# Work moved between the relu attention and the local attention of a two-layer attention kernel, and another order inside a local-attention unit

**Profile.** How to read it: one execution, slowest core, us unless ns; L and a number is a source line. 1 busy time by engine, 2 the same in 40 slices (tenths; PEclk the granted TensorE clock), 3 DMA queues, 4 the chain that set the end, 5 groups by cost and what they waited for, 6 DMA issues and landing times.

```text
span 715.6 us, 16394 instructions
## 1 busy us (share of the span) xinstructions
PE 671.9 (94%) x5784; PEld 544.3 (76%) x5784; DVE 482.8 (67%) x1110; ACT 403.4 (56%) x1490; POOL 258.8 (36%) x373
## 2 busy tenths in 40 slices
PE   4999999999999799999999999898899999999795
PEld 3878888788887466778787777887688788788674
DVE  4445544986644587678788777548778777877672
ACT  2326665222222457586777777658666656766751
POOL 1130000000001489767776776215445444423110
PEclk9999999999999999999999999999899999999999
DMA  9800200000000232333333333113655455545432
GB/s 251 330 2 1 60 1 6 1 1 1 1 0 16 63 88 69 89 83 87 98 84 82 83 94 91 45 38 120 189 171 188 159 160 168 161 139 162 134 114 63
DMA packets 66626, 66.09 MB, mean 92 GB/s; under 512 B 12368, under 2 KB 52400, under 8 KB 65904
## 3 DMA queue, kind: packets, MB, share of 16 engines
q1 hardware_dynamic: 58976, 44.78, 23.0%
q0 software_dynamic: 6224, 19.14, 7.6%
q10 hardware_dynamic: 1344, 1.11, 0.5%
HBM read 29.50 MB, written 18.61 MB: 67 GB/s over the span
## 4 chain that ended last, share of the span: by engine, by line
PE 80%; DVE 7%; ACT 3%; issue 3%; DVEq 2%; POOL 1%; DMA 1%; SPq 1%; POOLq 0%; ACTq 0%
PE ps L802 9%; PE ps L816 9%; PE ps L1107 7%; PE ps L854 7%; PE ps L1041 5%; PE ps L1082 5%; PE ps L1091 5%; PE ps L967 5%; PE ps L915 4%; PE ps L790 4%; PE ps L953 4%; PE ps L782 4%; PE ps L941 3%; PE ps L980 3%; ACT stage L1340 1%
## 5 line engine op out<-in xcount | busy, mean ns | idle before, releaser
L630 POOL TENSOR_TENSOR early<-stage 128x512 f32<-128x512 f32 x64 | 89.8, 1425 | 201.6 <-DVE stage L1674 192.8
L1340 ACT ACTIVATE stage<-ps,nmB 128x128 f32<-128x128 f32 x256 | 91.6, 387 | 49.9 <-DVE nmB L1770 49.9
L1408 ACT ACTIVATE early<-ps,nmC 128x128 f32<-128x128 f32 (+1 forms) x224 | 77.7, 361 | 56.9 <-DVE nmC L1846 56.7
L816 PE MATMUL ps<-stage 128*128 128x128 f32 (+2 forms) x448 | 86.0, 321 | 0.9 <-DVE sT L1664 0.7
L802 PE MATMUL ps<-stage,early 128*128 128x128 f32 (+2 forms) x448 | 86.7, 322 | 0.0
L802 PEld LDWEIGHTS ps<-stage,early 128*128 128x128 f32 x448 | 65.8, 192 | 25.5 <-issue 16.5
L816 PEld LDWEIGHTS ps<-stage 128*128 128x128 f32 x448 | 65.1, 191 | 11.3 <-issue 1.2
L854 PE MATMUL ps<-early 128*128 128x512 f32 x128 | 60.8, 596 | 0.0
L1274 ACT ACTIVATE stage<-ps 128x512 f32<-128x512 f32 x32 | 19.1, 597 | 72.7 <-PE ps L782 72.7
L1041 PEld LDWEIGHTS ps<-early,G 128*128 128x128 f32 x256 | 47.2, 192 | 14.8 <-ACT stage L1390 5.7
L1340 ACT ACTIVATION_READ_ACCUMULATOR stage<-ps,nmB 128x1 f32 x256 | 57.8, 226 | 0.0
(11 more groups left out here) (207 smaller groups left out, 1450.7 us busy)
## 6 DMA issues: line engine op xcount, KB each, us to landing
early<-early SPq DMA_DIRECT2D x256, 64.0 KB, 2.0
early<-prows SPq DMA_DIRECT2D x128, 64.0 KB, 2.2
prows<-stage POOLq DMA_DIRECT2D x24, 256.0 KB, 2.7
prows<-early POOLq DMA_DIRECT2D x24, 256.0 KB, 2.7
cos<-prows SPq DMA_DIRECT2D x64, 64.0 KB, 2.3
krows<-stage POOLq DMA_DIRECT2D x8, 320.0 KB, 2.7
stage<-krows SPq DMA_DIRECT2D x32, 80.0 KB, 2.6
x<-in_x SPq DMA_DIRECT2D x4, 256.0 KB, 7.1
```

What stands on the lines that cost most here:

```text
L630: pool.tensor_tensor(to, a, b, (ALU.subtract, ALU.add)[f]).then_inc(rot_in, 1)
L816: t = pe.matmul(ps[:, 3, q0:q1], vN[:, k % 2, m, :], simA[:, k % 2, s, at:at + q1 - q0], start=(h == 0 and s == 0 and m == 0), stop=(h == ...
L1340: t = act.activation(pB[:, u % 2, at, :], ps[:, 4 + h, i * P:(i + 1) * P], ACT.Exp, bias=nmB[:, u % 2, at:at + 1], accum_out=rsB[:, u % 2, ...
L1408: act.activation(pC[:, n % 2, hg, 0:m], ps[:, 5 + k, hg * P:hg * P + m], ACT.Exp, bias=nmC[:, k, hg:hg + 1], accum_out=rsC[:, k, hg:hg + 1])
```

**Old kernel.**

| what | us |
|---|---|
| median of 3 runs | 713.34 |
| lowest, highest | 712.76, 715.47 |
| profiled execution, own time | 717.38 |
| profiled execution, span | 715.6 |
| TensorE matmul busy | 671.9 (94%) |
| VectorE busy | 482.8 (67%) |
| ScalarE busy | 403.4 (56%) |
| GpSimd busy | 258.8 (36%) |
| mean granted TensorE clock | 0.992 |

**Reference program.**

```python
xn = layernorm(x)
# s: relu attention, 8 heads of 128
Q, K, V = xn @ Wq.T, xn @ Wk.T, xn @ Wv.T
s = xn + sum_heads((causal(relu(Q @ K.T)) / n) @ V)
# f, local part: 16 heads of 64, windows of 64, each with the window before it
q, k, v = split(layernorm(xn, ln_g, ln_b) @ w_qkv.T)
q, k = q * cos + rotate_half(q) * sin, k * cos + rotate_half(k) * sin
local = softmax(mask(q @ look_around(k).T / 8)) @ look_around(v) @ w_lo.T
# f, routed part: coordinate descent and top-k choose 32 queries and 128 keys a window and group
o = softmax(q_sel @ [null_k, k_sel].T / 8) @ [null_v, v_sel] @ w_out.T
f = (scatter_add(o) + local) / counts
out = x + s * silu(f)
```

**Modification.** It moves work in time and adds and removes almost none. In the relu attention: the first block of tokens is normalized ahead of the moments of the others, and TensorE waits for each block of 128 tokens by itself; the router's choices end two units earlier; two of the four W2C pairs (in units 17 and 19), all of the first four rotary steps (units 26, 27, 28 and 30), their GpSimd adds (into a second buffer, in the space of `loc`) and the codes (unit 29) are done inside the loop, and the scores of local unit 0 ahead of the last relu sums. In a local unit: TensorE does the projection right behind the scores; ScalarE does both heads' exps ahead of the evacuation of turned probabilities; VectorE does `b_rope` ahead of both norms; GpSimd adds behind both norms and shifts the values after that, the larger copy first and with no drains.

```diff
@@ -250,6 +250,11 @@
         end_of_rope = o - B * KV_SETS * D
         axB, o = part(stage, STAGE - 2 * N, [2, N])
         rot, o = part(early, 0, [2, 2, N])
+        rot_in_a, _ = part(loc[:].rearrange("p b n -> p (b n)"), 0, [2, 2, N])
+
+        def rotated(s):
+            return (rot_in_a if s < 4 else rot)[:, s % 2]
+
         qkT, o = part(early, after_b, [2, 2, 2, N])
         assert o <= EARLY, o
         nmB = sb("nmB", [P, 2, NW])
@@ -465,14 +470,13 @@
 
         NUA = B * HA
         J_GA, J_XNT, J_WV, J_XLNT, J_END = (0, 2), (1, 3, 4, 5), (6, 7), (8, 9, 10, 11), 12
-        AT_XNT, AT_LOGITS, AT_WV, AT_XLNT, AT_G2, AT_NULL, AT_B = (None, 1, 2, 2), 3, 4, (5, 5, 6, 6), 8, 12, (28, 30)
+        AT_XNT, AT_LOGITS, AT_WV, AT_XLNT, AT_G2, AT_NULL = (None, 1, 2, 2), 3, 4, (5, 5, 6, 6), 8, 12
+        AT_B, AT_W2C, AT_CODES = (26, 27, 28, 30), (17, 19), 29
         DESCEND_FROM, STEPS_A_UNIT, CHOOSE_FROM = 5, 2, 15
-        A_CHOICES = [3] * 6 + [2] * 8
+        A_CHOICES = [2] * 2 + [3] * 10
         NU = B * PAIRS
         NG = NU // 2
         PLACED = 2 * 2 * 16
-        W2C_LATE = 8
-        W2C_IN_A = 8 - W2C_LATE
         W_NULL, W_W2C = 2 * UNITS, 2 * UNITS + 1
 
         @block.sync
@@ -535,7 +539,7 @@
                     for h in range(2):
                         at, to = W * a + DH // 2 * h, DH * h + DH // 2 * f
                         sp.dma_start(qkT[to:to + DH // 2, j % 2, qk, a, :],
-                                     rot[at:at + DH // 2, qk, f, :]).then_inc(qk_placed[qk][a], 16)
+                                     rotated(2 * j + qk)[at:at + DH // 2, f, :]).then_inc(qk_placed[qk][a], 16)
 
             for j in range(NG):
                 if j >= 2:
@@ -617,13 +621,14 @@
             def add(s):
 
                 k, qk = s % 2, s % 2
-                pool.wait_ge(sT_in, B if s % 2 else B // 2)
+                if s >= 4:
+                    pool.wait_ge(sT_in, B)
                 pool.wait_ge(roped, 2 * (s + 1))
                 if s >= 2:
                     for a in range(2):
                         pool.wait_ge(qk_placed[qk][a], PLACED * (s // 2))
                 for f in range(2):
-                    to, a, b = rot[:, k, f, :], rc[:, k, f, :], rs[:, k, 1 - f, :]
+                    to, a, b = rotated(s)[:, f, :], rc[:, k, f, :], rs[:, k, 1 - f, :]
                     if qk == 1:
                         to = to.rearrange("p (r i t) -> p i r t", r=2, t=W)
                         a, b = (v.rearrange("p (i r t) -> p i r t", r=2, t=W) for v in (a, b))
@@ -634,10 +639,9 @@
                 pool.wait_ge(vB_in, u + 1)
                 if u >= 2:
                     pool.wait_ge(ax_out, 2 * (u - 1))
-                pool.tensor_copy(vS[0:W, u % 2], vB[0:W, u % 2])
-                pool.drain()
-                pool.tensor_copy(vS[W:P, u % 2, 1:BLK], vB[W:P, u % 2, 0:BLK - 1]).then_inc(vS_in, 1)
-                pool.drain()
+                pool.tensor_copy(vS[:, u % 2, 1:BLK], vB[:, u % 2, 0:BLK - 1]).then_inc(vS_in, 1)
+                pool.wait_ge(vS_in, 2 * u + 1)
+                pool.tensor_copy(vS[0:W, u % 2], vB[0:W, u % 2]).then_inc(vS_in, 1)
 
             def pick_columns(b):
 
@@ -663,27 +667,24 @@
                     pool.wait_ge(xt_placed[it - 1], 64)
                 pool.dma_start(krows, XS.rearrange("p j k c -> p (j k c)")).then_inc(keys_saved, 16)
 
-            add(0)
+            for s in range(4):
+                add(s)
             pool.drain()
             pool.wait_ge(pv_done, B)
             pool.memset(vS[W:P, :, 0, :], 0.0).then_inc(vS_zero, 1)
             pool.drain()
-            add(1)
-            shifted(0)
-            add(2)
-            add(3)
-            pool.wait_ge(s_rows, 16)
-            pool.wait_ge(w_in, W_W2C + 8)
             for u in range(NU):
-                if u > 0:
-                    shifted(u)
+                pool.wait_ge(norm_in, 2 * (u + 1))
                 if u + 4 < NU:
                     add(u + 4)
+                shifted(u)
                 if u < B:
                     pick_columns(u)
                 if u == B:
                     pool.wait_ge(xs0_in, 1)
                     pool.dma_start(k0rows, XS0.rearrange("p j b c -> p (j b c)")).then_inc(keys0_saved, 16)
+                    pool.wait_ge(s_rows, 16)
+                    pool.wait_ge(w_in, W_W2C + 8)
                     pool.wait_ge(chosen_in, 1)
                 if B <= u < B + B * KV_SETS:
                     gather(0, (u - B) // KV_SETS, 1 + (u - B) % KV_SETS)
@@ -754,8 +755,11 @@
 
             def turn_tokens(b, tokens, turned, at):
                 to = job(at)
-                pe.wait_ge(turned, b + 1)
+                if turned is s_xh2:
+                    pe.wait_ge(s_xh2, b + 1)
                 for k in range(BLK):
+                    if turned is s_xn:
+                        pe.wait_ge(s_xn, b * BLK + k + 1)
                     t = pe.transpose(to[:, k * P:(k + 1) * P], tokens[:, b * BLK + k, :], ident[:])
                 t.then_inc(prep_out, 1)
 
@@ -852,6 +856,53 @@
                     if s > 0:
                         pe.wait_ge(roped, 2 * s - 1 + f)
                     pe.matmul(bank(f), wqk[:, qk, f, p // 2, :], xlnT[:, b, :], start=True, stop=True).then_inc(qk_out, 1)
+
+            def code_columns():
+                pe.wait_ge(codes, 2)
+                pe.wait_ge(w_in, W_NULL + 1)
+                pe.wait_ge(roped, 2 * 3)
+                pe.transpose(ps[:, 0, 0:KV_ROWS], RE[0:KV_ROWS, 0:NKV], ident[0:KV_ROWS, 0:KV_ROWS])
+                rows = slice(Q_AT, Q_AT + Q_ROWS)
+                for g in range(G):
+                    pe.transpose(ps[:, 1, W + g * H:W + (g + 1) * H], NKT[:, g, :], ident[0:H, 0:H])
+                pe.transpose(ps[:, 1, 0:Q_ROWS], qhalf[rows, :], ident[rows, rows]).then_inc(code_out, 1)
+
...
@@ -890,58 +941,24 @@
                     weight_pair(2 * (k - AT_G2), 0, cq, ck, (0, 1))
                 if k == AT_NULL:
                     null_weights()
+                if k in AT_W2C:
+                    weight_pair(2 * AT_W2C.index(k), W_W2C, cv, co, (0, 1))
                 if k == AT_B[0]:
                     pe.wait_ge(s_wq, 1)
-                    pe.wait_ge(w_in, W_NULL + 1)
+                    pe.wait_ge(w_in, W_W2C + 4)
+                if k == AT_B[3]:
+                    pe.wait_ge(chosen_in, 1)
+                    pe.wait_ge(qcode_in, 1)
                 if k in AT_B:
                     b_project(AT_B.index(k))
+                if k == AT_CODES:
+                    code_columns()
+            pe.wait_ge(s_identb, 1)
+            pe.wait_ge(s_swapped, 2)
+            pe.wait_ge(s_bf, 1)
+            pe.wait_ge(s_late, 16 * N_LATE)
+            b_scores(0)
             a_sums(NUA - 1, 2)
-
...
 
             def b_turn_probs(u):
                 pe.wait_ge(vB_in, u + 1)
@@ -956,7 +973,7 @@
             def b_mix(u):
 
                 pe.wait_ge(pT_in, 2 * (u + 1))
-                pe.wait_ge(vS_in, u + 1)
+                pe.wait_ge(vS_in, 2 * (u + 1))
                 if u > 0:
                     pe.wait_ge(ax_in, u)
                 for i in range(BLK):
@@ -993,36 +1010,26 @@
                                   OHQ[:, b * BLK + j, :], start=True, stop=True)
                 t.then_inc(qsel_out, 1)
 
-            b_values(0)
-            pe.wait_ge(v_in, NUA)
-            pe.wait_ge(y_in, NUA)
-            pe.wait_ge(relu_in, 2 * NUA)
-            weight_pair(0, W_W2C, cv, co, (6, 7))
-            weight_pair(2, W_W2C, cv, co, (6, 7))
-            b_project(2)
-            code_columns()
-            weight_pair(4, W_W2C, cv, co, (6, 7))
-            weight_pair(6, W_W2C, cv, co, (6, 7))
-            b_project(3)
-            pe.wait_ge(qcode_in, 1)
-            pe.wait_ge(w_in, W_W2C + 8)
-            pe.wait_ge(vS_zero, 1)
-            pe.wait_ge(s_identb, 1)
-            pe.wait_ge(s_swapped, 2)
-            pe.wait_ge(s_bf, 1)
-            pe.wait_ge(s_late, 16 * N_LATE)
             for u in range(NU):
+                if u == 2:
+                    pe.wait_ge(w_in, W_W2C + 8)
+                    pe.wait_ge(vS_zero, 1)
                 if u > 1:
                     b_mix(u - 2)
-                b_scores(u)
+                if u > 0:
+                    b_scores(u)
+                if u + 4 < NU:
+                    b_project(u + 4)
                 if u > 0:
                     b_turn_probs(u - 1)
                 if u > 1:
                     b_out(u - 2)
-                if u + 4 < NU:
-                    b_project(u + 4)
-                if u > 0:
-                    b_values(u)
+                b_values(u)
+                if u == 0:
+                    pe.wait_ge(relu_in, 2 * NUA)
+                    pe.wait_ge(y_in, NUA)
+                if u < 2:
+                    weight_pair(4 + 2 * u, W_W2C, cv, co, (6, 7))
                 if u + 2 >= NU:
                     at = 2 * (u + 2 - NU)
                     pick_queries(at)
@@ -1297,7 +1304,6 @@
```

(174 more changed lines are left out.)

1 line of the change is left out of this document (removed).

**Effect.** Slower: a run takes 3.1% more time than it did.

| | before | after |
|---|---|---|
| median, us | 713.05 (4 runs) | 735.30 (4 runs, 733.92 to 737.51) |
| ratio | | 1.0308 (95% interval 1.0273 to 1.0342) |
| span of the profiled execution, us | 715.6 | 735.7 |
| TensorE, VectorE, ScalarE, GpSimd busy, us | 671.9, 482.8, 403.4, 258.8 | 680.4, 476.3, 406.7, 244.1 |

The kernel became slower by 3.1%. The first fence has the same view as the earlier trace rows for the kernel after (windows: stretch, length, busy time of TensorE, its weight loads, VectorE, ScalarE and GpSimd, granted clock, DMA share, GB/s).

What follows compares the result with a forecast made beforehand. TensorE was taken to bound the local attention, with ScalarE's new order closing a longer loop there. 713.3 us plus 22 for that loop minus 6 for filled gaps and the start gave about 729 us, between 715 and 737.

Steps and rivals of the forecast that it cites:

- The loop: Local attention: values to first maximum 3.58 us, maximum 0.72, eight exps 2.78, first evacuation about 0.6, next values; 7.7 us against 6.94.
- The price of the loop: Local attention: ScalarE's new order was to cost 0.75 us more a unit, 22 us in all.
- over about 30 units: Local attention: the 0.75 us more a unit was counted for about 30 units, giving 22 us.
- the values find their bank free: Local unit before the change: values need bank 2, freed by the first evacuation of turned probabilities, and needn't wait.
- Moves inside the unit can't shorten it: Local unit: moving b_project, rotary multiplies or GpSimd's adds removes no TensorE work, so the 6.94 us can't shrink.
- The gaps ahead of the local attention: Idle time filled by moves into the relu attention, say 5 us, and perhaps 1 us won at the start.
- The sum: Whole kernel: 713.3 + 22 - 6, about 729 us.
- the second term: Ahead of the local attention: 6 us won, 5 from filled gaps and 1 at the start.
- the first term: Local attention: 22 us lost, 0.75 us a unit over about 30 units, from ScalarE's new order.

**Why the forecast of a slower kernel was right, and which terms of its sum missed.**

**The main cause.** The change made ScalarE compute the exps of both heads of a local unit ahead of evacuating the turned probabilities of the unit before. The values of the unit need the PSUM bank that the first evacuation frees, so TensorE stood idle ahead of them: 25.8 us in 31 waits in the kernel after. With ScalarE's order alone put back in the changed kernel it took 702.7 us instead of 735.3, and with the new order alone put into the kernel before it took 742.4 us instead of 714.7 (the kernel before, timed again beside these runs). VectorE's new order has no part in it: with that put back the kernel took 737.6 us.

**The loop was right, in mechanism and size.** The forecast read four steps from the trace before (values to first maximum 3.58 us, maximum 0.72, eight exps 2.78, first evacuation with its latency about 0.6) and closed them to 7.7 us a unit. The trace after has 3.56, 0.73, 2.76 and 0.69, together 7.74. With one of the two evacuations put between the exps a unit took 7.28 us and the kernel 718.0, and the wait went from the values to the mix, which needs both evacuations. That shows the loop runs through the moment at which each evacuation ends.

**The price of the loop was too small: 22 us forecast, 27 to 33 measured.** The forecast took 0.75 us more a unit over about 30 units, on top of the kernel before. Put into the kernel before, the new order cost about 27 us (ratio 1.0374, interval 1.0347 to 1.0400); put back in the changed kernel it gave 33 (702.7 against 735.3). The step that failed is "over about 30 units": the last four units have no projection to do, so TensorE's own work there is shorter and the loop is not. The forecast's reading that the values find their bank free held in the middle of the kernel before but not there: its values already waited 0.97 us for the evacuation, and the wait became 2.37 us after. That alone is 5.6 us in four units. On top of it parts of the matmuls behind ran at a lower granted clock (below). From the scores of unit 28 to the last mix, the changed kernel took 10.4 us more than with ScalarE's order put back (7.4 up to the scores of unit 31 and 3.0 behind them), and the kernel before took 8.8 us more with the new order; 0.75 a unit gives 3. Here is unit 28, the first of the four: its values in the kernel before, then its stretch in the kernel after (timeline of TensorE: L915 and L876 are the values, L970 the turned probabilities, L997 the output, L984 the mix, L886 and L902 the scores of unit 29):

```profile
445.81 1.16 PE L915 MATMUL ps<-early 128*128 128x128 f32 x8 [0.97 <-ACT stage L1347]
```

```profile
455.45 1.09 PE L970 MATMUL ps<-ident,stage 128*128 128x128 f32 x8
456.38 1.06 PE L997 MATMUL ps<-early,stage 128*128 128x128 f32 x8
459.81 1.16 PE L876 MATMUL ps<-early 128*128 128x128 f32 x8 [2.37 <-ACT stage L1359]
460.89 1.92 PE L984 MATMUL ps<-stage 128*64 128x64 f32 x32
462.75 0.63 PE L886 MATMUL ps<-windowb,identb 64*64 64x512 bf16 x2
...
463.18 1.65 PE L902 MATMUL ps<-early 64*64 64x128 f32 x32
```

In the 26 units ahead of unit 28 the new order cost 17.0 us in the kernel before and 22.7 in the changed one, on both sides of the 19.5 that 0.75 a unit gives. Both ended at 7.73 or 7.74 us a unit; what differs is the unit without the new order, as follows.

**"Moves inside the unit can't shorten it" was wrong.** TensorE was 59.27 us busy in 60, and that was taken for the only limit. From unit 2 to 28 the distance of two units' scores was 7.08 us on average in the kernel before, and 6.87 in every unit once ScalarE's order was put back in the changed kernel: 5.4 us less over 26 units. The other limit is GpSimd. In the changed kernel with ScalarE's order put back, putting back GpSimd's whole part of a unit too, with its two drains and the smaller copy second, brought the average to 7.06 us and the kernel to 709.4; with only the order of adds and shift put back, and no drains, it was 6.87 and 704.9. So there the rewritten shift is worth 5.0 us between units 2 and 28, and about 4.5 of the kernel. Its drains and its order of copies were changed together and not tried apart; 1.4 us of idle time between the two copies in each of the 20 units behind a gather points to the drain. In the middle of the kernel before GpSimd likewise needed 6.93 us a unit itself (389.53 to 396.46, from copy to copy). But 3.4 of the 5.4 us lie in the five units from 2 to 7 there, at the first four of them ahead of any gather, where GpSimd spends 3.7 us a unit on picked columns; with GpSimd's whole part put back in the changed kernel no unit is long in that place. So the rewritten shift is not shown to be the whole of what held the kernel before back.

**The gaps ahead of the local attention.** Forecast were 5 us between the two attentions and 1 us at the start, 6 together; up to the scores of unit 2 the trace after is 4.66 us ahead. But 2.84 of it are at the start: the first matmul of the relu attention (`a_y`) runs at 10.38 us instead of 13.22, since VectorE no longer has the moments of the second batch element, whose input arrives at 8.46 us, in front of the first normalization. Only 1.8 us are left for the move of rotary steps, codes and W2C. The scores of unit 0 start 10.86 us earlier (234.00 against 244.86), but two W2C pairs now stand in units 0 and 1, and the scores of unit 1 wait 2.46 us for the exps. ScalarE's queue has the evacuation of unit 0's values (L1370) ahead of these exps (L1352), and it waits 4.99 us for those values:

```profile
238.45 1.16 PE L846 MATMUL ps<-stage 64*128 64x128 f32 x16
238.62 0.60 ACT L1370 ACTIVATE stage<-ps 128x512 f32<-128x512 f32 x1 [4.99 <-PE ps L876]
...
239.11 0.36 ACT L1352 ACTIVATE stage<-ps,nmB 128x128 f32<-128x128 f32 x1
...
242.07 0.40 PE L886 MATMUL ps<-windowb,identb 64*64 64x512 bf16 x2 [2.46 <-ACT stage L1352]
```

**The sum.** +22 and -6 gave 729 us, 6 under the 735.3 measured. What the two terms measured depends on which is put in first. ScalarE's new order first is +27, and all the rest on top of it -5 to -7 (735.3 us against 742.4; -5 by the two ratios), so the second term is about right and the first too small. The rest first is -12 (702.7 us against 714.7, ratio 0.9838, interval 0.9787 to 0.9888), and the new order on top of it +33. The two ways differ by about what the changed kernel gains inside a unit: it shows only where the loop does not set the unit. Either way the first term was too small, by 5 to 11 us. The gain inside a unit that the forecast had ruled out did not move the measured time, since the loop sets the unit there; the 6 us that were missing are about what the last units cost beyond the 3 us that 0.75 a unit gives (5.8 to 7.4 us). A part of that was the lower clock, which the forecast did not count on. Open is a part of the -12: 4.3 us of the difference between the two profiled executions lie in the routed attention, which the change does not touch. These executions are 13.8 us apart where the medians are 12.0, so some of it is the execution and not the kernel. In its first long stretch of lower clock the trace before shows 0.83 granted over 20 us, the changed kernel and the one with ScalarE's order put back 0.91 over the 20 us that answer to them; whether the change has a part in that was not tried.

**What to carry to other kernels.**

In a software pipeline of engines that work in order, follow each PSUM bank round the loop: from the engine that fills it to the one that frees it, through everything that stands in front of the freeing instruction in its queue. An instruction that frees a bank belongs ahead of long work whose result is needed later, and the sum of one turn of the loop from the trace told the new unit time here to 0.1 us; where the units lose a part of their work at the end, price those units by themselves. An engine that is nearly all busy is not always the only limit: look for a second one whose own cycle has the same length, since idle time at a drain doesn't show in its busy share. And what two changes are worth can depend on which is there first: two limits of nearly the same length hide each other's price.

**What the runs showed of the hardware.**

- Between two copies on GpSimd with a drain between them, and an indirect DMA issued just before, stood 1.4 us of idle time on average (20 times, 27.8 us in all in the kernel before; 1.1 to 1.5, and 2.65 once). In a unit without a gather the same two copies, with the same drain, stand 0.13 us apart (0.60 us from 429.80, then 430.53).
- GpSimd's adds and VectorE's multiplies from SBUF hinder each other. Apart, a pair of adds took 2.50 us and the norm's multiply 0.69. Beside each other in the kernel before, they took 2.95 and 0.73 (from 392.37 and 393.47), 2.51 and 1.19 (from 363.63 and 365.51), or 2.95 and 1.09 (from 378.50 and 379.23). The Trainium skill says in "SBUF — State Buffer", section "SBUF: two separate sides", that VectorE, with two inputs from SBUF, and GpSimd share a pair of ports by an exclusive lock, so that the loser waits. The trace agrees in that one of the two, or both, are longer by 0.40 to 0.50 us in these overlaps. Other overlaps came out otherwise: 2.96 and 1.47 from 431.35 and 431.69.
- In the last units of the changed kernel, the granted clock was 1.00 from 454.0 to 460.8 us, a stretch with the 2.37 us of idle time in it, and 0.57 in the next 4 us, close to half, which is the level of 1.2 GHz of the two (1.2 and 2.4):

```profile
454.00:460.80 6.80, 4.43 (x72) 3.90 (x66) 3.03 (x6) 4.48 (x19) 2.91 (x4) 1.00 0.26 61
460.80:464.80 4.00, 4.00 (x71) 3.43 (x69) 0.00 (x0) 1.20 (x2) 1.12 (x2) 0.57 0.41 102
464.80:477.00 12.20, 7.46 (x113) 6.64 (x110) 5.77 (x12) 8.68 (x38) 1.12 (x2) 1.00 0.01 2
```

  The mix took 1.92 us in it instead of 1.15 and the scores 1.65 instead of 1.04, and the unit 8.52 us instead of 7.74. The Trainium skill tells in "TensorE: Matmul & The Clock Gate", Part 1, that a gate lowers the array's clock by how busy the engine has lately been; the rows agree that idle time came first. It did not follow each time: with ScalarE's new order alone in the kernel before, the same units had waits of 2.36 us, and two of them kept 7.73 us and the full clock (1.00 from 461 to 483 us).
